# Macaron block (MoE, Mamba-2 mixer, MoE) on one core: the routed experts' second bias as two fp32r passes over stacked router weights

## The chip, the cores and the metric

One NeuronCore of a Trainium2 chip runs the whole program. The metric is the device time of one execution in microseconds.

## The reference

The input u is 8 sequences x 512 tokens x 128 features. Three residual layers follow one another:

```python
x = x + 0.5 * ffn(layernorm(x))
x = x + mamba(layernorm(x))
x = x + 0.5 * ffn(layernorm(x))
```

The feed-forward layer has 64 routed experts (hidden size 32, the best 8 per token) and 2 shared experts (hidden size 256):

```python
probs = softmax(xf @ router_w + router_b)
tw, ti = top_k(probs, 8);  tw = tw / sum(tw)
def body(acc, p):                       # for each expert e
    W1, B1, W2, B2, e = p
    h = silu(xf @ W1 + B1) @ W2 + B2
    cw = sum(where(ti == e, tw, 0.0), axis=-1)
    return acc + cw[:, None] * h, None
out = routed + sum over the shared experts of (silu(xf @ W1 + B1) @ W2 + B2)
```

cw is the router weight of an expert for a token, and is zero for all but 8 experts. The part of the sum that the change is about is the sum over the experts of cw * B2, the second bias: a product of a 64 x 512 matrix of router weights with the 64 x 128 matrix b2.

## The kernel before

**Runs and slots.** A run is one feed-forward layer of one sequence: 16 runs r = 0 to 15, side 0 (first layer) and side 1 (third) interleaved by the table `RUNS`. Each run has 20 blocks of 128 hidden units, 4 of the shared experts and then 16 of the routed ones (4 experts a block). Every engine walks the same list of slots n, one block each: run r has the slots 20 r to 20 r + 19. In a slot TensorE does `up` (block n, three fp32r passes that make up an fp32 product: L376 to L378), then its share of the mixer and of the router at that slot, then `down` (L390, one fp32 matmul, 128 x 128 by 128 x 512) of the block three slots earlier, which adds to `acc_ps`. ScalarE applies silu (L544), VectorE multiplies by the gates (L705) for routed blocks. `up` writes to one of three banks, and waits until the bank of three slots earlier has been read.

**The mixer** of sequence b (`anchor(b)` = 31 + 30 b, about 50 slots long) is woven in at fixed slots (`MT`). Two of its steps, exp at anchor + 10 and decays at anchor + 18, need other function tables on ScalarE.

**The router** of a run happens at fixed slots relative to the run's first (`ROUTER`, by class of run): statistics of x (VectorE L719, L724), GpSimd's rstd and shift (L918 to L925), the normalized x (ScalarE L550, r_xn), its transposes (TensorE L358), logits, exp, top 8 (VectorE L739 to L748), GpSimd's L943 and L949. L949 writes `cwq`, the router weights of 128 tokens: four blocks of 32 columns (one for each q, expert = 4 j + q), of which 16 are used. The rest was set to zero once, by the memset L1011. At slot `cwT` TensorE transposes cwq (L358), and ScalarE copies the result to `weights` (L576): 128 partitions x 512 tokens, with experts on 4 x 16 of the partitions and zeros on the others.

**The gates.** SyncE's `rows_out` (L309) sends the four groups of 16 partitions of `weights` to `gate_rows` in DRAM, a DMA each. `gate_in` (L318) then brings each routed block's four rows back, broadcast over 32 partitions each, four DMAs a block, into a ring of four gates. SyncE's queue holds nothing else but the stores of x.

**The bias.** In `down`, behind block k = `SHARED` = 4, L394 adds the bias: `b2q` (128 x 128, b2 in the same padded order, part of `small`) by `weights`, one fp32 matmul for each run.

An fp32r operand has to be written as fp32r by an engine; ScalarE's copy rounds it, and `x - rounded(x)` is its low part (as for `xn_hi` and `xn_lo`, L565 and L934).

Of the kernel before, what the change touches and what calls it, by code (L numbers as in the profile page):

```python
# [50 lines left out]
LAG = 3  # L51
W1_CHUNK = 4
# [30 lines left out]
WT = dict(hi=[-15, -13, -13, -9, -9], lo=[-14, -12, -12, -8, -8], mixer=9, mixer_lo=10)  # L83
# [130 lines left out]
def tensors(nc, ctx):  # L214
# [40 lines left out]
    m.cwq = sb("cwq", [P, 2, TPB, 4, 32])  # L255
# [37 lines left out]
    "consts", "cwq_zeroed", "w1_hi", "w1_lo_dve", "w1_lo_pool", "win_hi", "win_lo", "a_exp", "a_neg", "half_sb2",  # L293
# [3 lines left out]
    "r_stats", "r_moments", "r_var", "r_neg_mean", "r_rstd", "r_shift", "r_xn", "r_xT", "xn_hi", "xn_lo", "weights",  # L297
# [48 lines left out]
def tensor_program(pe, nc, m, s):  # L346
# [347 lines left out]
def vector_program(dve, nc, m, s):  # L694
# [13 lines left out]
    def router(r, rel):  # L708
# [32 lines left out]
        if rel == STEPS[r]["rest"]:  # L741
# [171 lines left out]
def pool_program(pool, nc, m, s):  # L913
# [97 lines left out]
    nc.gpsimd.memset(m.cwq[:, :, :, :, :], 0.0).then_inc(s["cwq_zeroed"], 1)  # L1011
    pool.wait_ge(s["cwq_zeroed"], 1)
# [37 lines left out]
def packed(inputs):  # L1050
# [9 lines left out]
    b2q = np.zeros((4, 32, D), np.float32)  # L1060
    b2q[:, 0:E // 4] = f["b2"].reshape(E // 4, 4, D).transpose(1, 0, 2)
# [3 lines left out]
        f["router_w"], b2q.reshape(P, D), f["W_out"].reshape(D, 2, P).transpose(2, 1, 0).reshape(P, 2 * D)], axis=1)  # L1065
# [23 lines left out]
```

## Time and profile before

| | us |
|---|---|
| median of 3 runs (lowest, highest) | 742.63 (742.18, 743.33) |
| the profiled execution | 742.61 |
| its span from first to last instruction | 740.9 |
| TensorE matmuls busy | 713.8 (96%) |
| VectorE, ScalarE, GpSimd busy | 444.6, 456.2, 267.2 |
| L394, the bias: 32 instructions (16 matmuls), mean 601 ns each | 16.6 |
| L949, cwq: 64 instructions, mean 332 ns | 19.3 |

A matmul's record is longer than the time that it takes from the stream, since one starts while the one before drains: times between starts are the measure. An fp32 matmul shows as two records (x2). Idle time of an engine is given with what ended it. Times in a timeline count from the start of the span.

### The profile page before, as it was taken

The numbers are of one execution on the slowest core, as the hardware profiler recorded it, in microseconds if no ns is written. First come the engines' busy times: TensorE is split into PE (matmuls) and PEld (weight loads), VectorE is DVE, ScalarE is ACT, GpSimd is POOL, SyncE is SP. The second block draws the span as 40 slices with busy tenths as digits, with TensorE's granted clock in tenths as the row PEclk, the third lists the DMA queues.
The fourth block names the chain that finished last, engine by engine and source line by source line (L and its number), as shares of the span: only waits on it lengthen the run. The fifth ranks groups of instructions, "written<-read, shape, count | busy, mean of one in ns | idle before, by whom it ended". The sixth has DMA issues, their size and how long they took to land.

```text
span 740.9 us, 10715 instructions
## 1 busy us (share of the span) xinstructions
PE 713.8 (96%) x3024; PEld 478.1 (65%) x3024; DVE 444.6 (60%) x1177; ACT 456.2 (62%) x833; POOL 267.2 (36%) x460
## 2 busy tenths in 40 slices
PE   6899999998999999989999999999999999999997
PEld 5556656765676667656766676567666756666663
DVE  3254576568476766674865766568666675664432
ACT  5556677657656765776577556855775577445542
POOL 4212152536251543263423543444425253422100
PEclk8999999999999999999999999999999999999999
DMA  7354433333233243423522333324232433343553
GB/s 292 89 143 118 129 90 116 83 91 92 80 106 108 64 107 79 115 81 82 129 79 87 87 100 102 101 79 110 71 93 82 105 99 94 111 109 102 134 142 100
DMA packets 53707, 77.47 MB, mean 105 GB/s; under 512 B 17808, under 2 KB 17936, under 8 KB 53264
## 3 DMA queue, kind: packets, MB, share of 16 engines
q1 hardware_dynamic: 53360, 76.49, 37.0%
q8 instruction: 25, 0.41, 0.2%
q10 hardware_dynamic: 288, 0.29, 0.2%
q14 instruction: 34, 0.28, 0.1%
HBM read 72.51 MB, written 4.19 MB: 104 GB/s over the span
## 4 chain that ended last, share of the span: by engine, by line
PE 74%; POOL 9%; DVE 5%; ACT 5%; SPq 3%; DMA 2%; issue 2%; DVEq 0%; POOLq 0%; ACTq 0%
PE acc_ps L390 29%; PE up_ps L376 8%; PE up_ps L377 8%; PE up_ps L378 8%; PE d_ps L512 4%; PE b_ps L358 3%; SPq L318 2%; POOL seg_hi L961 2%; POOL seg_lo L963 2%; PE acc_ps L394 2%; PE b_ps L409 2%; PE a_ps L503 2%; PE a_ps L494 1%; PE d_ps L508 1%; ACT L596 1%
## 5 line engine op out<-in xcount | busy, mean ns | idle before, releaser
L390 PE MATMUL acc_ps<-hidden,w 128*128 128x512 f32 x640 | 326.7, 596 | 1.5 <-DVE hidden L705 1.5
L705 DVE TENSOR_TENSOR hidden<-up_ps,gates 128x512 f32<-128x512 f32 x256 | 174.2, 687 | 202.0 <-ACT up_ps L544 154.3
L544 ACT ACTIVATE up_ps<-up_ps,small 128x512 f32<-128x512 f32 x256 | 166.7, 658 | 182.8 <-PE up_ps L378 182.1
L376 PE MATMUL up_ps<-xn_hi,w_hi 128*128 128x512 f32 x320 | 243.7, 761 | 4.2 <-DVE hidden L705 2.5
L390 PEld LDWEIGHTS acc_ps<-hidden,w 128*128 128x128 f32 x640 | 110.3, 190 | 26.0 <-issue 7.4
L377 PE MATMUL up_ps<-xn_lo,w_hi 128*128 128x512 f32 x320 | 126.8, 396 | 0.0
L378 PE MATMUL up_ps<-xn_hi,w_lo 128*128 128x512 f32 x320 | 126.4, 395 | 0.0
L376 PEld LDWEIGHTS up_ps<-xn_hi,w_hi 128*128 128x128 f32 x320 | 60.8, 190 | 82.9 <-issue 57.9
L377 PEld LDWEIGHTS up_ps<-xn_lo,w_hi 128*128 128x128 f32 x320 | 60.8, 190 | 69.1 <-issue 68.4
L378 PEld LDWEIGHTS up_ps<-xn_hi,w_lo 128*128 128x128 f32 x320 | 60.3, 188 | 14.4
L544 ACT ACTIVATE hidden<-up_ps,small 128x512 f32<-128x512 f32 x64 | 43.1, 687 | 26.8 <-PE up_ps L378 26.1
L961 POOL TENSOR_TENSOR seg_hi<-dA_hi,upto 128x512 fp32r<-128x512 f32 x32 | 33.3, 1040 | 24.3 <-DVE dA_lo L792 24.3
L934 POOL TENSOR_TENSOR xn_lo<-r_xT,xn_hi 128x512 fp32r<-128x512 f32 x16 | 20.5, 1282 | 58.0 <-ACT xn_hi L565 58.0
L975 POOL TENSOR_TENSOR dx_after<-tok,dt_after 128x256 f32<-128x256 f32 x24 | 15.1, 628 | 70.8 <-ACT tok L649 70.6
L990 POOL TENSOR_SCALAR mean_sq<-sum_sq 128x1 f32<-128x1 f32 x32 | 7.2, 225 | 81.1 <-ACT square L656 80.8
L836 DVE TENSOR_TENSOR cb_mask<-tok,upto 128x128 f32<-128x128 f32 x32 | 16.3, 508 | 33.1 <-ACT tok L649 33.1
L802 DVE SCALAR_TENSOR_TENSOR gate_chan<-d_ps,small,gate_chan 128x511 f32<-128x511 f32 (+2 forms) x48 | 35.7, 743 | 0.6
L512 PEld LDWEIGHTS d_ps<-dx,mix 128*128 128x128 f32 x256 | 33.3, 191 | 2.8 <-issue 1.3
L550 ACT ACTIVATE r_xn<-x_res,r_shift,r_rstd 128x128 f32<-128x128 f32 x64 | 26.3, 483 | 13.7 <-POOL r_shift L925 13.7
L963 POOL TENSOR_TENSOR seg_lo<-dA_lo,upto 128x512 fp32r<-128x512 f32 x32 | 33.3, 1040 | 0.0
L512 PE MATMUL d_ps<-dx,mix 128*128 128x64 f32 x256 | 32.3, 269 | 0.0
L839 DVE TENSOR_TENSOR mix<-seg,cb_mask 128x512 f32<-128x512 f32 x32 | 29.5, 921 | 1.1
(184 smaller groups left out, 1087.7 us busy)
## 6 DMA issues: line engine op xcount, KB each, us to landing
gates<-gate_rows SPq DMA_DIRECT2D x1024, 64.0 KB, 2.0
gate_rows<-weights SPq DMA_DIRECT2D x64, 32.0 KB, 1.7
out_x<-x_res SPq DMA_DIRECT2D x8, 256.0 KB, 2.3
x_res<-in_x SPq DMA_DIRECT2D x1, 1536.0 KB, 14.0
w<-in_w SPq DMA_DIRECT2D x1, 1280.0 KB, 10.4
gate_chan<-in_w SPq DMA_DIRECT2D x1, 1024.0 KB, 7.8
x_res<-in_x SPq DMA_DIRECT2D x2, 256.0 KB, 7.2
seg<-in_win SPq DMA_DIRECT2D x1, 386.0 KB, 10.8
```

What stands on the lines that cost most here:

```text
L376: nc.tensor.matmul(o, wh, m.xn_hi[:, r % 2, :], start=True, stop=False)
L377: nc.tensor.matmul(o, wh, m.xn_lo[:, r % 2, :], start=False, stop=False)
L378: nc.tensor.matmul(o, wl, m.xn_hi[:, r % 2, :], start=False, stop=True).then_inc(s["up_ready"], 1)
L390: nc.tensor.matmul(m.acc_ps[:, :], m.w2[:, k * P:(k + 1) * P], m.hidden[:, n % RING, :], start=k == 0, stop=k == BLOCKS - 1).then_inc(s["d ...
L512: last = nc.tensor.matmul(d_ps[:, h * HD:(h + 1) * HD], m.mix[:, t % 2, h, :], m.dx[:, t % 2, h * HD:(h + 1) * HD], start=True, stop=True)
L544: nc.scalar.activation(o if is_routed(n) else m.hidden[:, n % RING, :], o, ACT.Silu, bias=m.small[:, C_B1 + block_of(n):C_B1 + block_of(n) ...
L550: last = nc.scalar.activation(o[:, t, :], m.x[:, b, t * D:(t + 1) * D], ACT.Identity, bias=shift[:, t:t + 1], scale=rstd[:, t:t + 1])
L705: nc.vector.tensor_tensor(m.hidden[:, n % RING, :], m.up_ps[n % UP_BANKS][:, :], m.gates[:, g % GATE_RING, :], ALU.mult).then_inc(s["gated ...
L802: nc.vector.scalar_tensor_tensor(m.chan[:, c, back:], m.bank[bank][:, 0:SEQ - back], m.conv_w[:, c, TAPS - 1 - back:TAPS - back], m.chan[: ...
L839: nc.vector.tensor_tensor(m.mix[:, t % 2, :, :], m.seg[:, t, :, :], m.cb_mask[:, t % 2, :].unsqueeze(1).to_broadcast([P, NH, P]), ALU.mult ...
L961: nc.gpsimd.tensor_tensor(m.seg_hi[:, t, :, :], m.dA_hi[:, t, :].bitcast(F32).unsqueeze(2).to_broadcast([P, NH, P]), upto, ALU.mult)
L963: nc.gpsimd.tensor_tensor(m.seg_lo[:, t, :, :], m.dA_lo[:, t, :].bitcast(F32).unsqueeze(2).to_broadcast([P, NH, P]), upto, ALU.mult).then_ ...
```

## The change

`weights` gets another layout: the 64 experts (order q, j) on partitions 0 to 63, and the same 64 once more on 64 to 127, since GpSimd writes each weight twice into `cwq`. A new tile `weights_r` (fp32r) is made of it: ScalarE rounds all 128 partitions (slot cwT + 1), then VectorE replaces partitions 64 to 127 by what the rounding left (slot cwT + 2). b2 is stacked twice, and split once into `b2_hi` (rounded, ScalarE, slot 0) and `b2_lo` (the rest, VectorE, slot 1). The bias is then two fp32r matmuls over `weights_r`, with b2_hi and with b2_lo, behind block `B2_AT` = 8 instead of 4. `rows_out` is one DMA of 64 partitions instead of four of 16. The memset of cwq and its wait are gone.

```diff
+B2_AT = SHARED + 4
-WT = dict(hi=[-15, -13, -13, -9, -9], lo=[-14, -12, -12, -8, -8], mixer=9, mixer_lo=10)
+WT = dict(hi=[-15, -13, -13, -9, -9], lo=[-14, -12, -12, -8, -8], b2=0, b2_lo=1, mixer=9, mixer_lo=10)
...
+for step in STEPS:
+    step.update(weights_hi=step["cwT"] + 1, weights_lo=step["cwT"] + 2)
...
-    m.cwq = sb("cwq", [P, 2, TPB, 4, 32])
+    m.cwq = sb("cwq", [P, 2, TPB, 2, E])
...
     def rows_out(r):
         sp.wait_ge(*done(s["weights"], r))
-        for q in range(EPB):
-            sp.dma_start(m.gate_rows[r % 2, q, :, :], m.weights[q * HE:q * HE + ROUTED, r % 2, :]
-                         ).then_inc(s["rows_out"], 16)
+        sp.dma_start(m.gate_rows[r % 2, :, :, :].rearrange("q j n -> (q j) n"), m.weights[0:E, r % 2, :]
+                     ).then_inc(s["rows_out"], 16)
...
         if j == 0:
-            sp.wait_ge(s["rows_out"], (r + 1) * EPB * 16)
+            sp.wait_ge(s["rows_out"], (r + 1) * 16)
...
-        if k == SHARED:
-            pe.wait_ge(*done(s["weights"], r))
-            nc.tensor.matmul(m.acc_ps[:, :], m.b2q, m.weights[:, r % 2, :], start=False, stop=False)
+        if k == B2_AT:
+            if r == 0:
+                pe.wait_ge(*done(s["b2_lo"], 0))
+            pe.wait_ge(*done(s["weights_lo"], r))
+            nc.tensor.matmul(m.acc_ps[:, :], m.b2_hi[:, :], m.weights_r[:, r % 2, :], start=False, stop=False)
+            nc.tensor.matmul(m.acc_ps[:, :], m.b2_lo[:, :], m.weights_r[:, r % 2, :], start=False, stop=False)
...
+        if rel == STEPS[r]["weights_hi"]:
+            nc.scalar.activation(m.weights_r[:, r % 2, :], m.weights[:, r % 2, :], ACT.Copy
+                                 ).then_inc(s["weights_hi"], 1)
...
+    def b2_hi():
+        act.wait_ge(s["small_in"], 16)
+        nc.scalar.activation(m.b2_hi[:, :], m.b2, ACT.Copy).then_inc(s["b2_hi"], 1)
...
+        if rel == STEPS[r]["weights_lo"]:
+            dve.wait_ge(*done(s["weights_hi"], r))
+            nc.vector.tensor_tensor(m.weights_r[E:, p, :], m.weights[E:, p, :], m.weights_r[E:, p, :].bitcast(F32),
+                                    ALU.subtract).then_inc(s["weights_lo"], 1)
...
+        if n == WT["b2_lo"]:
+            dve.wait_ge(*done(s["b2_hi"], 0))
+            nc.vector.tensor_tensor(m.b2_lo[:, :], m.b2, m.b2_hi[:, :].bitcast(F32), ALU.subtract
+                                    ).then_inc(s["b2_lo"], 1)
...
                 last = nc.gpsimd.tensor_tensor(
-                    m.cwq[:, p, t, :, 0:E // 4], m.probs[:, p, t, :].rearrange("p (j q) -> p q j", q=4),
-                    m.top_inv[:, p, t:t + 1].unsqueeze(2).to_broadcast([P, 4, E // 4]), ALU.mult)
+                    m.cwq[:, p, t, :, :].rearrange("p u (q j) -> p u q j", q=EPB),
+                    m.probs[:, p, t, :].rearrange("p (j q) -> p q j", q=EPB).unsqueeze(1
+                                                                          ).to_broadcast([P, 2, EPB, ROUTED]),
+                    m.top_inv[:, p, t:t + 1].unsqueeze(2).unsqueeze(3).to_broadcast([P, 2, EPB, ROUTED]), ALU.mult)
...
-    nc.gpsimd.memset(m.cwq[:, :, :, :, :], 0.0).then_inc(s["cwq_zeroed"], 1)
-    pool.wait_ge(s["cwq_zeroed"], 1)
```

In the changed file the bias is L399 and L400, rounding L586, the subtraction L766, cwq L972, rows_out L312, gate_in L321, `up` L379 to L381, `down` L393, silu L550 and the gates' product L720.

What it does to the order, on three engines. TensorE in run 3, around its blocks 4 to 8 (slot 71 is the up block that ends with the third row; up0_ps, up1_ps, up2_ps are the three banks). Before, with no bias in this stretch:

```order
L376 MATMUL up2_ps<-xn_hi,w1_hi 128x512
L377 MATMUL up2_ps<-xn_lo,w1_hi 128x512
L378 MATMUL up2_ps<-xn_hi,w1_lo 128x512
L494 MATMUL a_ps<-wout,yT 128x128 x2
L437 MATMUL c_ps<-xT_hi,wc_hi 128x512
L438 MATMUL c_ps<-xT_lo,wc_hi 128x512
L439 MATMUL c_ps<-xT_hi,wc_lo 128x512
L390 MATMUL acc_ps<-hidden,w2 128x512
L376 MATMUL up0_ps<-xn_hi,w1_hi 128x512
L377 MATMUL up0_ps<-xn_lo,w1_hi 128x512
L378 MATMUL up0_ps<-xn_hi,w1_lo 128x512
L390 MATMUL acc_ps<-hidden,w2 128x512
```

and now:

```order
L379 MATMUL up2_ps<-xn_hi,w1_hi 128x512
L380 MATMUL up2_ps<-xn_lo,w1_hi 128x512
L381 MATMUL up2_ps<-xn_hi,w1_lo 128x512
L500 MATMUL a_ps<-wout,yT 128x128 x2
L443 MATMUL c_ps<-xT_hi,wc_hi 128x512
L444 MATMUL c_ps<-xT_lo,wc_hi 128x512
L445 MATMUL c_ps<-xT_hi,wc_lo 128x512
L393 MATMUL acc_ps<-hidden,w2 128x512
L399 MATMUL acc_ps<-weights_r,b2_hi 128x512
L400 MATMUL acc_ps<-weights_r,b2_lo 128x512
L379 MATMUL up0_ps<-xn_hi,w1_hi 128x512
L380 MATMUL up0_ps<-xn_lo,w1_hi 128x512
L381 MATMUL up0_ps<-xn_hi,w1_lo 128x512
L393 MATMUL acc_ps<-hidden,w2 128x512
```

The two bias passes stand at the end of slot 71, behind its down block; the fp32 bias had stood four slots earlier.

VectorE at slots 77 to 79, in the router of run 4, after the change (logits and peak belong to run 5):

```order
L720 TENSOR_TENSOR hidden<-up2_ps,gates 128x512
L745 TENSOR_TENSOR logits<-b_ps,rows 128x256
L750 TENSOR_REDUCE peak<-logits 128x4
L720 TENSOR_TENSOR hidden<-up0_ps,gates 128x512
L766 TENSOR_TENSOR weights_r<-weights,weights_r 64x512
L720 TENSOR_TENSOR hidden<-up1_ps,gates 128x512
```

The subtraction is new; before, the second and the third L720 of this piece (then L705) followed each other.

SyncE at the border of two runs, after the change:

```order
L321 DMA gates<-gate_rows 32x512 x64
L312 DMA gate_rows<-weights 64x512
L321 DMA gates<-gate_rows 32x512 x64
```

Before, four DMAs of 16 partitions stood in the place of the one of 64.

## Rows read from the trace of the kernel before

**Rows 1.** The page: busy us (share) x instructions; TensorE's granted clock in 40 slices.
```profile
PE 713.8 (96%) x3024; PEld 478.1 (65%) x3024; DVE 444.6 (60%) x1177; ACT 456.2 (62%) x833; POOL 267.2 (36%) x460
...
PEclk8999999999999999999999999999999999999999
```

**Rows 2.** The waits by engine: who waited for whom, us in total, times, longest.
```profile
DVE hidden L705 <- DMA gates<-gate_rows: 38.2, 27, 8.6
...
PE b_ps L358 <- POOL cwq L949: 4.1, 5, 0.9
```

**Rows 3.** TensorE's timeline, run 15: start us, length us, instruction.
```profile
719.21 0.40 PE L378 MATMUL up_ps<-xn_hi,w_lo 128*128 128x512 f32 x1
719.44 1.02 PE L390 MATMUL acc_ps<-hidden,w 128*128 128x512 f32 x2
...
720.53 0.39 PE L377 MATMUL up_ps<-xn_lo,w_hi 128*128 128x512 f32 x1
```

**Rows 4.** TensorE's timeline, run 6, the bias and what follows.
```profile
301.63 1.02 PE L394 MATMUL acc_ps<-weights,small 128*128 128x512 f32 x2
...
302.72 0.40 PE L377 MATMUL up_ps<-xn_lo,w_hi 128*128 128x512 f32 x1
```

**Rows 5.** Timeline of the first cluster, run 3.
```profile
166.20 0.66 ACT L544 ACTIVATE up_ps<-up_ps,small 128x512 f32<-128x512 f32 x1 [0.49 <-PE up_ps L378]
...
172.02 0.20 POOL L918 TENSOR_SCALAR r_var<-r_moments 128x4 f32<-128x4 f32 x1 [5.10 <-DVE r_moments L724]
...
175.70 0.63 PE L358 MATMUL b_ps<-ident,r_xn 128*128 128x128 f32 x4 [0.64 <-ACT r_xn L550]
...
178.69 1.16 POOL L949 TENSOR_TENSOR cwq<-probs,top_inv 128x64 f32<-128x64 f32 x4
...
180.00 0.63 PE L358 MATMUL b_ps<-ident,cwq 128*128 128x128 f32 x4 [0.86 <-POOL cwq L949]
```

**Rows 6.** GpSimd's groups by line (busy us, mean ns, idle before), then cwq in run 3.
```profile
L949 POOL TENSOR_TENSOR cwq<-probs,top_inv 128x64 f32<-128x64 f32 x64 | 19.3, 332 | 1.7
...
L938 POOL TENSOR_TENSOR logits<-logits,peak 128x256 f32<-128x256 f32 x16 | 9.8, 615 | 45.2 <-DVE peak L735 45.2
...
L925 POOL TENSOR_TENSOR r_shift<-r_neg_mean,r_rstd 128x4 f32<-128x4 f32 x16 | 3.2, 203 | 2.3
...
L1002 POOL MEMSET minus_half<- 128x4 f32 x1 | 0.1, 102 | 0.3 <-POOLq L1078 0.3
...
133.54 1.16 POOL L949 TENSOR_TENSOR cwq<-probs,top_inv 128x64 f32<-128x64 f32 x4
...
136.02 0.60 PE L358 MATMUL b_ps<-ident,cwq 128*128 128x128 f32 x4
```

**Rows 7.** Timeline of the start: weights sent, gates fetched, first product.
```profile
21.42 1.73 SPq L309 DMA_DIRECT2D gate_rows<-weights  x4
...
24.42 5.87 SPq L318 DMA_DIRECT2D gates<-gate_rows  x13
...
27.98 0.69 DVE L705 TENSOR_TENSOR hidden<-up_ps,gates 128x512 f32<-128x512 f32 x1 [8.63 <-DMA gates<-gate_rows]
```

**Rows 8.** DMA issues: form, KB each, median us to landing.
```profile
gate_rows<-weights SPq DMA_DIRECT2D x64, 32.0 KB, 1.7
out_x<-x_res SPq DMA_DIRECT2D x8, 256.0 KB, 2.3
```

**Rows 9.** Timeline of the end: the last down block.
```profile
735.05 1.12 PE L390 MATMUL acc_ps<-hidden,w 128*128 128x512 f32 x2 [0.82 <-DVE hidden L705]
```

**Rows 10.** ScalarE's rounding as a group; L839 (ns min/median/max).
```profile
L565 ACT ACTIVATE xn_hi<-r_xT 128x512 fp32r<-128x512 f32 x16 | 9.9, 621 | 0.1
...
L839 DVE TENSOR_TENSOR mix<-seg,cb_mask x32: 691/985/989, 122.2 to 654.6; 128x512 f32<-128x512 f32 x32
```

**Rows 11.** Timeline behind the first cluster, slots 78 and 79.
```profile
184.68 0.66 ACT L544 ACTIVATE up_ps<-up_ps,small 128x512 f32<-128x512 f32 x1 [1.25 <-PE up_ps L378]
...
187.03 0.69 DVE L705 TENSOR_TENSOR hidden<-up_ps,gates 128x512 f32<-128x512 f32 x1 [0.71 <-ACT up_ps L544]
```

More of the change, by code:

```diff
@@ L237, in tensors @@
     m.router_w = m.small[:, C_RW:C_B2]
-    m.b2q = m.small[:, C_B2:C_WOUT]
+    m.b2 = m.small[:, C_B2:C_WOUT]
+    m.b2_hi, m.b2_lo = sb("b2_hi", [P, D], F32R), sb("b2_lo", [P, D], F32R)
     m.xn_hi, m.xn_lo = sb("xn_hi", [P, 2, SEQ], F32R), sb("xn_lo", [P, 2, SEQ], F32R)
-    m.weights = sb("weights", [P, 2, SEQ])
+    m.weights, m.weights_r = sb("weights", [P, 2, SEQ]), sb("weights_r", [P, 2, SEQ], F32R)
     m.gates = sb("gates", [P, GATE_RING, SEQ])
@@ L292 @@
     "rows_in", "small_in", "w1_shared_in", "w1_routed_in", "w2_in", "win_in", "x0_in", "x1_in", "x_in",
-    "consts", "cwq_zeroed", "w1_hi", "w1_lo_dve", "w1_lo_pool", "win_hi", "win_lo", "a_exp", "a_neg", "half_sb2",
+    "consts", "b2_hi", "b2_lo", "w1_hi", "w1_lo_dve", "w1_lo_pool", "win_hi", "win_lo", "a_exp", "a_neg", "half_sb2",
     "up_ready", "silu_done", "gated", "down_done", "ffn_y", "x_updated", "stored",
@@ L296 @@
     *[f"{bank}_{end}" for bank in "abcd" for end in ("ready", "read")],
-    "r_stats", "r_moments", "r_var", "r_neg_mean", "r_rstd", "r_shift", "r_xn", "r_xT", "xn_hi", "xn_lo", "weights",
+    "r_stats", "r_moments", "r_var", "r_neg_mean", "r_rstd", "r_shift", "r_xn", "r_xT", "xn_hi", "xn_lo", "weights", "weights_hi", "weights_lo",
     "logits", "peak", "shifted", "probs", "top", "rest", "top_sum", "top_inv", "top_probs", "cwq",
@@ L414, in router @@
             pe.wait_ge(*done(s["cwq"], r))
-            transposed(b_ps, [m.cwq[:, r % 2, t, :, :].rearrange("p q j -> p (q j)") for t in range(TPB)],
+            transposed(b_ps, [m.cwq[:, r % 2, t, :, :].rearrange("p u e -> p (u e)") for t in range(TPB)],
                        s["b_ready"])
@@ L684, in scalar_program @@
                 w1_hi(c)
+        if n == WT["b2"]:
+            b2_hi()
         if n == WT["mixer"]:
@@ L1059, in packed @@
     win = np.concatenate([win[0:ZW], win[ZW + CB * P:], win[ZW:ZW + CB * P]], axis=0).T
-    b2q = np.zeros((4, 32, D), np.float32)
-    b2q[:, 0:E // 4] = f["b2"].reshape(E // 4, 4, D).transpose(1, 0, 2)
+    b2 = f["b2"].reshape(ROUTED, EPB, D).transpose(1, 0, 2).reshape(E, D)
     small = np.concatenate([
@@ L1064, in packed @@
         f["conv_w"].reshape(CB, P, TAPS).transpose(1, 0, 2).reshape(P, CB * TAPS),
-        f["router_w"], b2q.reshape(P, D), f["W_out"].reshape(D, 2, P).transpose(2, 1, 0).reshape(P, 2 * D)], axis=1)
+        f["router_w"], np.concatenate([b2, b2], axis=0), f["W_out"].reshape(D, 2, P).transpose(2, 1, 0).reshape(P, 2 * D)], axis=1)
     rows = np.concatenate([f["router_b"], f["dt_bias"], f["A_log"], f["D_param"]]).reshape(1, N_ROWS)
```

## The prediction

> **What bounds the kernel now.** I read the page's busy times first: TensorE is busy 713.8 of 740.9 us at nearly full clock, every other engine 62% or less [rows 1]. Second the waits by engine: TensorE has few, and two kinds matter here, five waits for GpSimd's router weights (L949, 4.1 us together) and none for the bias matmul itself; VectorE idles 38.2 us for the gates' DMAs, mostly early and late [rows 2]. So time taken out of TensorE's stream counts at full size except (a) where a chain on other engines sets TensorE's pace, and (b) in the first and last run, where SyncE's queue does. Third the timelines, to find those places.
>
> **The bias matmul on TensorE.** One pass of the fp32r kind follows the next after 0.23 us (719.21 to 719.44). An fp32 matmul is two instructions: L390 starts at 719.44, and L377, which has one pass (L376) ahead of it, at 720.53, so the pair takes 1.09 - 0.23 = 0.86 us [rows 3]. The bias matmul L394 takes the same: 302.72 - 301.63 - 0.23 = 0.86 us [rows 4]. After the change it is two fp32r passes, 0.46 us. They still stand between an fp32 pair and an fp32r pass, so no new kind of transition arises. Saving: 0.40 us in each of 16 runs. For run 0 it counts nothing (below), and run 15's stands in the end term: 14 x 0.39 = **-5.5 us**.
>
> **Its new place.** The bias moves four down blocks later. In runs 3, 6, 9 and 12 that matters. ScalarE's L544 at 166.20 waits for TensorE's pass L378 of slot 71; from there a chain runs without TensorE: ScalarE's two table loads and exponentials, VectorE's statistics, GpSimd from 172.02 to 179.85 with hardly a gap, and TensorE waits 0.64 us for r_xn at 175.70 and 0.86 us for cwq at 180.00 [rows 5]. Three more clusters like it stand at 318 to 324, 462 to 468 and 606 to 612 us. Before, the 0.86 us of the bias lay four slots earlier, ahead of the chain's root, on the path. Now its 0.46 us comes at the end of slot 71, behind the root, and goes into the 0.64 us of waiting. So there the whole 0.86 us is won, 0.46 us more than above: 4 x 0.46 = **-1.8 us**.
>
> **GpSimd's cwq.** It writes each expert's weight twice, 128 elements an instruction instead of 64; four instructions a run. 64 elements take 332 ns, a tiny operation (4 elements) 203 ns, 256 elements (L938) 615 ns [rows 6]. The slope of L949's own kind is (332 - 203) / 60 = 2.1 ns an element, that of L938 1.6 ns. I take 2.0 ns: +0.125 us an instruction, **+0.5 us** a run. Bounds: nothing, if the cost lies in the instruction and not in its elements; twice the row, +0.33 us an instruction or +1.3 us a run, if the pattern with one more dimension costs as much again per element. In the four clusters TensorE waits for just this (0.86 us at 180.00, POOL busy up to it), so 4 x 0.5 = **+2.0 us**. In the other runs but 0 and 1, cwq ends over 1 us before its transposes (134.70 against 136.02 in run 3 [rows 6]) and the growth hides. Run 1's transposes start at once behind cwq, in the stretch that the gates pace: +0.2 us is left.
> A rule against it: the Trainium skill, "GPSIMD Engine Reference", section 7, "Performance pitfalls for Q7 kernels", has a source step of over 8 bytes cost about 2.9 cycles an element instead of 1.9, and L949 reads every fourth number. The rows lean that way, 2.1 ns against L938's 1.6 ns; what a higher rate still would make of the time is rival 3.
>
> **rows_out on SyncE.** Four DMAs of 32 KB become one of 128 KB. An issue costs 0.46 us (13 in 5.87 us), so the queue gets 3 x 0.46 = 1.4 us back in each run [rows 7]. The transfer is longer: 32 KB land after 1.7 us, 256 KB after 2.3 us [rows 8]; I take +0.4 us for 128 KB (bounds 0 and +0.6). Net 1.0 us earlier gates. This counts only where gates pace TensorE. Run 0: weights, rows_out at 21.42, first gates issued at 24.42, VectorE idle 8.63 us until 27.98, and then issue behind issue as long as run 0 lasts [rows 7]; there the bias saving turns into waiting and the queue's own gain is what is left: -1.0 + 0.5 (cwq) = **-0.5 us**. Run 15: the last downs wait for gated blocks, up to 0.82 us [rows 9]; its own bias saving (0.39) or the queue's gain (1.0) shows, whichever chain is later. I take **-0.7 us**.
>
> **What the added work hides behind.** ScalarE's rounding (like L565, 621 ns) and VectorE's subtraction come once a run. Between 691 and 985 ns I take 0.8 us for the latter, the range of L839, which also reads two SBUF tiles [rows 10]. For run 4, right behind a cluster, the rounding fits into the 1.25 us that ScalarE waits at 184.68 and the subtraction (0.8 us) about fills the 0.71 us of idling ahead of L705 at 187.03 [rows 11]; other classes have as much or more. If that cover were gone, L705 would come later by what sticks out, and behind it TensorE's next up block. Behind the subtraction nothing but L705 queues on VectorE, and the bias waits for it some ten slots later. I cost both at nothing, bound 0.3 us in four runs. b2_hi and b2_lo (a 128 x 128 copy and subtraction) fall in slots 0 and 1, ahead of the gates' wait of 8.63 us: nothing. The memset of cwq ran before GpSimd had anything to do: nothing.
>
> **Sum.** -5.5 - 1.8 + 2.0 + 0.2 - 0.5 - 0.7 = -6.3 us. I keep 0.3 us for the cover that may stick out: -6.0. The profiled execution took 742.61 us (span 740.9), the median of the runs is 742.63, so the difference is nil: **736.6 us**.
>
> **Rivals.**
> 1. *GpSimd's longer cwq costs its upper bound.* 1.3 us instead of 0.5: 4 x 0.8, and the start 0.7 more: 740.5 us. For it: GpSimd's 4-dimensional pattern has no row. Against: a broadcast of a like kind (L938) is cheap. Chance 0.12.
> 2. *The wait doesn't swallow the bias passes.* If the cluster's root lay behind slot 71 (VectorE's state, say), the 0.46 us would stay in the path: 738.4 us. Against: the idle of 0.49 us before 166.20 that L378 ends [rows 5]. 0.12.
> 3. *Strided reading is dearer than the slope shows.* L949 reads every fourth number, L938 each one. If the fixed part of an instruction is as small as the 102 ns of a four-column memset [rows 6], L949's elements cost (332 - 102) / 64 = 3.6 ns, so +0.23 us an instruction and +0.9 us a run: 4 x 0.4, and 0.4 at the start, 738.6 us. For it: L949's slope over L938's; against: the tiny tensor operation's 203 ns. 0.07.
> The rule of the Trainium skill in the part on cwq is of this kind.
> 4. *Slower.* The subtraction L766 on VectorE reads two SBUF tiles. Such an operation takes 985 ns instead of 691 where GpSimd is at work [rows 10]; if it lands between L705 and the next block in every run and each time TensorE's ring of three banks is empty, the full 0.985 us is paid 16 times: 15.8 - 6.0 gives 752.4 us. It decides from 0.38 us a run on. Against: VectorE idles 0.7 us or more just there [rows 11]. 0.06.
> The Trainium skill, "SBUF — State Buffer", section "SBUF: two separate sides", has VectorE operations with two SBUF inputs and GpSimd shut each other out for a whole instruction; the two lengths of L839 agree with that.
> 5. *Nothing to see.* The freed 0.39 us come back as waits of TensorE for ScalarE, VectorE or gates, since all of them are paced within a block: the -5.5 falls away and only queue and cluster terms stay, about -0.5: 742.0 us. Against: between clusters TensorE shows hardly any wait [rows 2]. 0.08. It is also what would show if the two passes took 0.43 us each.
> The forecast itself has 0.55.
>
> **Numbers.** A measurement of this kernel can tell some 0.2%, 1.5 us, from no change; faster means under 741.1 us. The forecast, rivals 1 to 3 lie there (rival 1 narrowly, a fifth of it not): 0.84. Rival 5 and the rest of 1: 0.10. Slower, rival 4: 0.06. The forecast's own range: cwq at its lower bound gives 2.5 us more, the end 0.3 more, so 733.8; upwards rivals 1 and 2. Range 733.5 to 740.5 us, with rivals 4 and 5 left out.
>
> **What would show it.** L399 and L400 with 0.23 us from start to start; TensorE's busy time down by some 6 us; the waits of L358 for r_xn in the four clusters shorter by about 0.46 us, those for cwq longer by 0.5 us (3.4 us in the four become 5.4); L972 at about 450 ns (under 350 or over 600 would refute the term); the first L720 at 27.5 us or so; the first gates' issue 1 us closer to weights; no new wait of TensorE for L720 behind L766. A new row of waits on L399 for weights_lo would refute the placing, and ups waiting for L720 by 6 us or more would make rival 5 or 4 true.

## The result, and the profile after

The changed kernel takes 740.44 us, median of 8 runs (739.07 to 743.71), against 742.97 (742.01 to 743.71) for the kernel before beside it: ratio 0.9972, 95% interval 0.9961 to 0.9984. It is faster, by 2.5 us, where 6.0 were forecast. The profiled execution took 740.2 us (span 738.4), 2.4 less than that of before.

Its busy times:

```profile
PE 709.1 (96%) x3024; PEld 477.7 (65%) x3024; DVE 457.4 (62%) x1194; ACT 465.2 (63%) x850; POOL 275.7 (37%) x459
```

TensorE has 4.7 us less work [rows 1], where some 6 were forecast. The groups by line (busy us, mean ns, idle before):

```profile
L972 POOL TENSOR_TENSOR cwq<-probs,top_inv 128x128 f32<-128x128 f32 x64 | 27.3, 459 | 1.7
...
L399 PE MATMUL acc_ps<-weights_r,b_hi 128*128 128x512 f32 x16 | 12.7, 792 | 0.0
L766 DVE TENSOR_TENSOR weights_r<-weights,weights_r 64x512 fp32r<-64x512 f32 x16 | 12.1, 757 | 0.6
...
L586 ACT ACTIVATE weights_r<-weights 128x512 fp32r<-128x512 f32 x16 | 10.0, 626 | 0.0
```

cwq went from 332 to 459 ns an instruction [rows 6], the +0.125 us of the forecast. L399 includes what is left of the fp32 pair ahead of it; L400 follows after 0.23 us. The waits by engine:

```profile
PE b_ps L361 <- POOL cwq L972: 7.3, 6, 1.4
...
PE a_ps L509 <- POOL dx_after L1000: 1.5, 7, 0.2
PE b_ps L415 <- ACTq L569: 0.9, 1, 0.9
```

The waits for cwq grew from 4.1 to 7.3 us [rows 2], and the last two entries are of another kind. Where they act shows a comparison of the two timelines block by block: the start of each block's last up pass in the kernel before is subtracted from its start here. The shift that each run adds (us, minus is faster):

```
run                     forecast  changed  e5_before_moved  e3_cwq64  e9_before_cwq128
0                        -0.5      +1.05    +1.37            -0.14     +1.10
1                        -0.2      +0.46    +0.78            +1.06     -0.33
2, 5, 8, 11, 14 (sum)    -1.95     -2.22    -0.10            -2.20     -0.07
3, 6, 9, 12 (sum)        -1.4      -1.18    -3.42            -3.46     +3.78 (one fall of the clock, 1.6)
4, 7, 10 (sum)           -1.2      +0.31    +1.38            +0.29     -0.05
13                       -0.4      -0.38    +0.01            -0.39      0.00
15 and the end           -0.7      -0.48    -0.34            -1.05     +0.41
kept for the cover       +0.3
sum                      -6.0      -2.44    -0.32            -5.9      +4.84
```

Block by block the steps (changes of the shift from one block to the next) are sharp: in nearly every run -0.86 us where the fp32 bias stood and +0.46 where the two passes stand. In runs 4, 7 and 10 the block behind the first step gives +0.47 back, and run 1 gives back 1.15 two blocks on. In runs 3, 6, 9 and 12 the +0.46 is followed by -0.45 (absorbed in the wait for r_xn) and then by +0.54 (cwq). A single execution's start varies: the first block alone is between 0.93 us earlier and 0.97 later than in the profile of before, so the run 0 line means little within 1 us.

Behind the removed bias of run 4, the changed kernel's TensorE:

```profile
205.88 0.39 PE L381 MATMUL up_ps<-xn_hi,w_lo 128*128 128x512 f32 x1
206.49 0.67 PE L509 MATMUL a_ps<-dx_after,tok 128*128 128x256 f32 x2 [0.22 <-POOL dx_after L1000]
```

The same place in the kernel before:

```profile
204.59 1.02 PE L394 MATMUL acc_ps<-weights,small 128*128 128x512 f32 x2
204.91 0.61 POOL L975 TENSOR_TENSOR dx_after<-tok,dt_after 128x256 f32<-128x256 f32 x1
...
206.14 0.59 PE L503 MATMUL a_ps<-dx_after,tok 128*128 128x256 f32 x2
```

After the change 0.61 us lie between 205.88 and 206.49, where passes follow one another at 0.23; with 0.08 us that the pair of L509 takes longer this is the step of 0.47. dx_after starts on GpSimd at 205.73, behind the mixer's rstd and shift, 3.24 us after VectorE's statistics (202.49) that begin this chain; before, it was 3.25 us (201.66 to 204.91). The chain begins ahead of the place where the bias stood. So the saving did not move it, and the 0.86 us of the fp32 bias had covered its last part. Run 1, four instructions of two engines:

```profile
69.80 1.65 ACT L556 ACTIVATE xn<-x_res,shift,rstd 128x128 f32<-128x128 f32 x4 [3.18 <-POOL shift L948]
...
71.35 0.57 ACT L567 ACTIVATE r_xT<-b_ps 128x512 f32<-128x512 f32 x1
72.04 0.66 ACT L550 ACTIVATE up_ps<-up_ps,small 128x512 f32<-128x512 f32 x1
72.07 1.08 PE L415 MATMUL b_ps<-small,r_xT 128*128 128x64 f32 x8 [0.91 <-ACTq L569]
```

The logits wait for r_xT, which queues on ScalarE behind xn. The subtraction had also gone in ahead of router statistics on VectorE (58.12 us, while the gates paced it). The first cluster and the start:

```profile
175.98 0.63 PE L361 MATMUL b_ps<-ident,r_xn 128*128 128x128 f32 x4 [0.18 <-ACT r_xn L556]
...
180.81 0.63 PE L361 MATMUL b_ps<-ident,cwq 128*128 128x128 f32 x4 [1.40 <-POOL cwq L972]
```

```profile
20.75 1.08 PE L361 MATMUL b_ps<-ident,cwq 128*128 128x128 f32 x4 [1.23 <-POOL cwq L972]
...
21.87 0.60 ACT L582 ACTIVATE weights<-b_ps 128x512 f32<-128x512 f32 x1 [1.43 <-PE b_ps L361]
...
22.49 0.50 SPq L312 DMA_DIRECT2D gate_rows<-weights  x1
...
24.79 4.53 SPq L321 DMA_DIRECT2D gates<-gate_rows  x10
...
28.17 0.69 DVE L720 TENSOR_TENSOR hidden<-up_ps,gates 128x512 f32<-128x512 f32 x1 [7.95 <-PE acc_ps L393]
```

0.64 - 0.46 = 0.18 us for r_xn, as foreseen, and 0.86 + 0.54 = 1.40 for cwq [rows 5]. At the start rows_out goes out at 22.49 instead of 21.42 and the first gates 2.30 us behind it instead of 3.00 [rows 7]: the queue gained 0.7 us and the chain ahead of it lost 1.07. The first product comes at 28.17 instead of 27.98, where 27.5 was forecast. The windows (length, busy times of five engines, granted clock, DMA share, GB/s) show the second level of the clock there:

```profile
20.70:22.00 1.30, 1.25 (x5) 1.25 (x6) 0.00 (x0) 0.13 (x1) 1.22 (x3) 0.50 0.00 0
22.00:26.50 4.50, 4.50 (x8) 2.16 (x7) 0.00 (x0) 3.21 (x7) 0.40 (x2) 0.51 0.20 55
```

That is 1.2 instead of 2.4 GHz; TensorE had idled 2.22 us ahead of 18.56 and then these 1.23. The transposes took 1.08 us instead of 0.63.

### The profile page after: what moved, and what is told of

Its sections match the earlier page's. It is cut to its first block, busy times and chain, and to the rows that moved or that the text cites. A ratio compares the mean times of both kernels' runs of the same rounds, so it can differ in the third digit from the quotient of the medians.

```text
span 738.4 us, 10700 instructions
## 1 busy us (share of the span) xinstructions
PE 709.1 (96%) x3024; PEld 477.7 (65%) x3024; DVE 457.4 (62%) x1194; ACT 465.2 (63%) x850; POOL 275.7 (37%) x459
## 4 chain that ended last, share of the span: by engine, by line
PE 68%; POOL 11%; DVE 6%; ACT 5%; SPq 5%; issue 2%; DMA 2%; DVEq 0%; POOLq 0%; ACTq 0%
PE acc_ps L393 26%; PE up_ps L380 7%; PE up_ps L381 7%; PE up_ps L379 7%; SPq L321 5%; PE d_ps L518 4%; PE b_ps L361 3%; POOL seg_hi L986 2%; POOL seg_lo L988 2%; PE b_ps L415 2%; PE a_ps L509 2%; PE a_ps L500 2%; DVE hidden L720 1%; PE d_ps L514 1%; DMA gates<-gate_rows 1%
## 5 line engine op out<-in xcount | busy, mean ns | idle before, releaser
L393 PE MATMUL acc_ps<-hidden,w 128*128 128x512 f32 x640 | 327.4, 597 | 1.6 <-DVE hidden L720 1.6
L720 DVE TENSOR_TENSOR hidden<-up_ps,gates 128x512 f32<-128x512 f32 x256 | 174.3, 687 | 190.2 <-ACT up_ps L550 141.3
L550 ACT ACTIVATE up_ps<-up_ps,small 128x512 f32<-128x512 f32 x256 | 167.2, 657 | 171.5 <-PE up_ps L381 170.6
L379 PE MATMUL up_ps<-xn_hi,w_hi 128*128 128x512 f32 x320 | 238.1, 744 | 3.9 <-ACT hidden L550 2.2
L393 PEld LDWEIGHTS acc_ps<-hidden,w 128*128 128x128 f32 x640 | 110.6, 191 | 26.5 <-issue 8.0
L381 PE MATMUL up_ps<-xn_hi,w_lo 128*128 128x512 f32 x320 | 126.3, 395 | 0.0
L379 PEld LDWEIGHTS up_ps<-xn_hi,w_hi 128*128 128x128 f32 x320 | 60.7, 190 | 79.4 <-issue 54.9
L381 PEld LDWEIGHTS up_ps<-xn_hi,w_lo 128*128 128x128 f32 x320 | 60.2, 188 | 14.4
L550 ACT ACTIVATE hidden<-up_ps,small 128x512 f32<-128x512 f32 x64 | 43.1, 687 | 22.5 <-PE up_ps L381 21.7
```

The source lines that it names most:

```text
L379: nc.tensor.matmul(o, wh, m.xn_hi[:, r % 2, :], start=True, stop=False)
L381: nc.tensor.matmul(o, wl, m.xn_hi[:, r % 2, :], start=False, stop=True).then_inc(s["up_ready"], 1)
L393: nc.tensor.matmul(m.acc_ps[:, :], m.w2[:, k * P:(k + 1) * P], m.hidden[:, n % RING, :], start=k == 0, stop=k == BLOCKS - 1).then_inc(s["d ...
L550: nc.scalar.activation(o if is_routed(n) else m.hidden[:, n % RING, :], o, ACT.Silu, bias=m.small[:, C_B1 + block_of(n):C_B1 + block_of(n) ...
L720: nc.vector.tensor_tensor(m.hidden[:, n % RING, :], m.up_ps[n % UP_BANKS][:, :], m.gates[:, g % GATE_RING, :], ALU.mult).then_inc(s["gated ...
```

## The experiments

Medians, each beside runs of the kernel before (742.8 to 743.0):

```
changed                740.44   e7_doubled          740.44   e13_after_late_cwT   742.91
e1_old_place           741.01   e8_no_bias          740.16   e14_before_late_cwT  752.81
e2_mixed_place         740.13   e9_before_cwq128    748.54   e15_all              741.12
e3_cwq64               736.74   e10_best            734.47   e16_after_fill       741.34
e4_both                735.19   e11_fill            735.51   e17_no_bias_fill     738.08
e5_before_moved        741.38   e12_one_cwq         733.92   e18_one_of_512       739.39
e6_four_dmas           740.73
```

**Place of the bias.** e1: `B2_AT = SHARED`.

> The changed kernel with its two bias passes back in the place of the old one (behind the down matmul of block 4 instead of 8). Theory P (place): the old fp32 bias matmul stood in a stretch where TensorE, without it, waits for a chain that began with the update of x (0.47 us in each of runs 4, 7 and 10, up to 1.15 us in run 1), and the new place stands in one where it is absorbed in runs 3, 6, 9 and 12 (0.45 us each). So here: slots 89, 149 and 209 lose nothing (-1.4 us), run 1 gains 0.3 to 1.1, the four clusters lose 4 x 0.45 = 1.8: about 740.0 us, 739.2 to 741.0. Rival G (the 0.47 us come from GpSimd's longer writing of cwq, whatever the place): runs 4, 7, 10 keep their wait, only the 1.8 is added: 742.2.

Measured 741.01 us (0.9972, 0.9961 to 0.9983). The median alone, 1.0 us over theory P and 1.2 under G, would not decide; the timeline does. Runs 4, 7, 10 shift by -0.30, -0.45, -0.42 instead of +0.19, +0.05, +0.07, run 1 by +0.06, and the clusters 6, 9 and 12 by +0.16 to +0.21 instead of -0.3. Run 3 lost 1.6 us more, at the lower clock. So theory P holds and G falls. In run 1 the old place saves 0.41 us and two blocks on 0.71 is given back, more than was saved.

e2: `if k == (B2_AT if r % 3 == 0 else SHARED):`

> The changed kernel with the two passes at block 8 in runs 0, 3, 6, 9, 12, 15 and at block 4 in the others. Theory P: keeps the absorption of the four clusters and takes back the waits of runs 4, 7, 10 (-1.4) and part of run 1 (-0.3 to -1.1): 738.2 us, 737.5 to 738.9. Rival G: nothing gained, 740.4.

Measured 740.13 us (0.9965), above the 737.5 to 738.9 of theory P. Its trace shows the 1.4 us and the 0.4 of run 1 won, and 1.6 us lost in run 12 at the lower clock. The median didn't get what the steps gave; with a shorter cwq (e4) it did.

e5: the kernel before with `if k == SHARED + 4:` ahead of L394.

> The kernel before with one edit: its fp32 bias matmul stands behind the down matmul of block 8 instead of block 4, nothing else. Theory P: the old place covered a wait of 0.47 us in each of runs 4, 7 and 10 and of 0.3 to 0.9 in run 1, which now show; in runs 3, 6, 9 and 12 the moved matmul is absorbed, up to the 0.64 us that TensorE waited for r_xn there. Sum -4 x 0.64 + 3 x 0.47 + 0.6 = -0.6: 742.4 us (741.8 to 743.0), with steps of +0.47 at slots 89, 149 and 209. Rival G (those waits come from GpSimd's longer cwq): no steps at those slots, 740.4.

Measured 741.38 us (0.9979, 0.9971 to 0.9988): moving alone gains 1.55. The steps at slots 89, 149 and 209 are +0.46, +0.45, +0.46 with cwq 64 wide, which excludes GpSimd's cwq as their cause. In run 1 0.64 us come back. I had the absorption too small: the clusters swallow all of the 0.86 us (steps of -0.85 to -0.87). In the first cluster of the kernel before, the last up pass ahead of the transposes of r_xn (175.70 [rows 5]) is

```profile
174.68 0.39 PE L378 MATMUL up_ps<-xn_hi,w_lo 128*128 128x512 f32 x1
```

and in e5 the two follow each other without a wait:

```profile
176.83 0.39 PE L378 MATMUL up_ps<-xn_hi,w_lo 128*128 128x512 f32 x1
177.06 0.60 PE L358 MATMUL b_ps<-ident,r_xn 128*128 128x128 f32 x4
```

From start to start 1.02 us became 0.23: the wait held 0.79 us, more than its 0.64 of idling, since the last pass still drains in the first part of it. The rest of the 0.86 is regained in the transposes and the block behind them; the wait for c_ps there is 0.48 us in both.

**The width of cwq.** e3:

```
-    m.cwq = sb("cwq", [P, 2, TPB, 2, E])
+    m.cwq = sb("cwq", [P, 2, TPB, E])
...
+            transposed(b_ps[0:E, :], [m.cwq[:, r % 2, t, :] for t in range(TPB)], s["b_ready"])
...
+            nc.vector.tensor_tensor(m.weights_r[E:, p, :], m.weights[0:E, p, :], m.weights_r[0:E, p, :].bitcast(F32),
```

> The changed kernel with GpSimd writing cwq 64 elements wide again; TensorE transposes 64 columns, ScalarE copies and rounds 64 partitions, and VectorE's subtraction reads partitions 0 to 63 and writes the low part to 64 to 127. Theory C (the longer cwq is what run 0 and run 1 lost, beside the four clusters): 4 x 0.54 = 2.2 off the clusters, 0.4 off run 1 and 0.5 to 1.2 off run 0: 737.0 us, 736.5 to 737.5; TensorE's first wait for cwq back to 0.7 us and its clock not lower from 20.7 on. Rival S (run 0's loss comes from the rounding and subtraction of b2 ahead of the first gates): only the clusters and run 1: 738.0.

Measured 736.74 us (736.12 to 737.88; 0.9919, 0.9907 to 0.9932), 3.7 us off the change. GpSimd and TensorE's wait in cluster one:

```profile
L971 POOL TENSOR_TENSOR cwq<-probs,top_inv 128x64 f32<-128x64 f32 x64 | 18.5, 320 | 1.7
```

```profile
179.68 0.60 PE L361 MATMUL b_ps<-ident,cwq 128*64 128x128 f32 x4 [0.85 <-POOL cwq L971]
```

The high and low part need not come from GpSimd twice: VectorE reads partitions 0 to 63 and writes 64 to 127. The median speaks for theory C (736.5 to 737.5) against S (738.0). I was wrong on the clock at the start: here too the transposes took 1.04 us.

e9, the kernel before with `m.cwq[:, p, t, :, :].rearrange("p q (u j) -> p q u j", u=2)` as output and both inputs broadcast over u.

> The kernel before with one edit: GpSimd writes each cwq 128 elements wide (the 64 values twice; the second bias has zero rows there, so the sums stay the same). Theory C: 4 x 0.54 in the clusters, 0.4 in run 1, 0.5 to 1.2 in run 0, and in some executions TensorE's clock falls behind the longer wait for cwq in a cluster, 1.6 us each time: 743.0 + 3.3 = 746.3 (745.6 to 747.5). Rival (the forecast's own price for the longer cwq, 2.5): 745.5.

Measured 748.54 us (747.44 to 749.07; ratio 1.0073): +5.6, over both theories. Its trace, the fastest of its five runs, has +0.53 to +0.55 in three clusters and 2.17 in the fourth, and +1.10 in run 0. The other four have a lower mean granted clock than it (0.988 to 0.990 against 0.992), so further falls may be in them; that is not shown. e4 has the edits of e2 and e3 together.

> Both of the two before: cwq 64 wide, and the mixed place. Theories P and C add up: 740.4 - 2.2 - 3.4 = 734.8 us (734.0 to 736.0). If run 1's chain is covered twice they add up to less, about 735.8; with P false 737.0.

Measured 735.19 us (734.87 to 735.69; 0.9895). The place is worth 1.55 us here, what the blocks' steps give: 1.4 in runs 4, 7 and 10 and 0.3 in run 1.

**A fall of the clock behind the wait.** e8 leaves L399 and L400 out and keeps their waits.

> The changed kernel with both bias passes left out of TensorE's work (the second bias of the routed experts is missing from the output); everything that prepares them stays. Theory A (absorption): each run gains the 0.46 us of the two passes, except runs 3, 6, 9 and 12, where TensorE then waits longer for r_xn, and run 0, which the gates pace: 11 x 0.46 = 5.1, so 735.3 us (734.9 to 735.8). Rival (they cost in all 16): 733.1.

Measured 740.16 us (737.53 to 741.45), a miss by 4.9: only 0.3 below the change, though the block steps are as theory A says (-0.46 in each run, +0.45 back in each cluster). Its second cluster on TensorE, and the granted clock around it:

```profile
322.13 0.71 PE L361 MATMUL b_ps<-ident,cwq 128*128 128x128 f32 x4 [1.39 <-POOL cwq L970]
322.63 1.92 PE L393 MATMUL acc_ps<-hidden,w 128*128 128x512 f32 x2
323.56 1.42 PE L379 MATMUL up_ps<-xn_hi,w_hi 128*128 128x512 f32 x1
324.77 0.63 PE L380 MATMUL up_ps<-xn_lo,w_hi 128*128 128x512 f32 x1
```

```profile
321.00:322.50 1.50, 0.37 (x4) 0.40 (x5) 1.47 (x4) 0.87 (x2) 1.50 (x4) 1.00 0.47 138
322.50:325.00 2.50, 2.50 (x7) 1.37 (x6) 2.50 (x4) 0.60 (x1) 2.50 (x4) 0.51 0.62 130
325.00:330.00 5.00, 5.00 (x23) 3.58 (x22) 3.08 (x7) 2.94 (x6) 1.59 (x2) 0.91 0.29 87
```

After 1.39 us of waiting the clock goes from 1.00 to 0.51 (1.2 GHz) and the blocks behind lose 1.6 us; run 9 has a second one. The waits of this length in runs 3 and 12 have none behind them.
The Trainium skill, "TensorE: Matmul & The Clock Gate", Part 1, gives 1.2 GHz for an idle and 2.4 GHz for a busy TensorE; the windows agree (0.51 and 1.00).

Another 2.0 us go at the end, where the last gates pace TensorE and what it saves turns into waiting: run 15 and the end shift by +1.51 here against the change's -0.48. There the clock is at 0.53 from 732 us on, and the last down block takes 1.89 us instead of 1.12:

```profile
731.91 1.89 PE L393 MATMUL acc_ps<-hidden,w 128*128 128x512 f32 x2 [0.83 <-DVE hidden L718]
```

Counted over all the traces here, for the longest wait in each of the four clusters:

```
wait in the cluster                            waits  falls of 1.6 us
0.57 or 0.83 to 0.86 us                        28     0
1.12 us (e18)                                   4     2
1.39 to 1.40 us                                28     5
1.71 to 1.77 us (e13, e14, e15)                12     5
1.40 filled by idle matmuls (e16, e17)          8     0
```

The sum of TensorE's waits in a cluster does not sort them: it is 1.98 us in the kernel before, with no fall, and 1.78 in e18, with two.

e13 moves cwT of the routers 4, 7, 10, 13 from -4 to -3 in the table; e14 does so in the kernel before, e15 in e12.

> The changed kernel with one edit: in runs 4, 7, 10 and 13 the transposes of cwq come one slot later, behind one block (a down and three up matmuls, 1.56 us) that stood behind their wait. Theory W (the longer cwq costs what it does because TensorE waits for it at its queue's head, 1.40 us each in the profile, and its clock falls behind that wait in some executions, 1.6 us each time): no wait for cwq in the four clusters and no fall of the clock there: 740.4 - 4 x 1.4 - about 0.8 = 734.0 us (733.5 to 736.0), with a spread of the runs under 2 us. Rival L (another chain that ends as late, VectorE's or ScalarE's, takes the wait's place): 738 to 740.4. Rival N (the spread has nothing to do with that wait): 734.8 with the same spread as before, 739.1 to 743.7 shifted.

> The kernel before with the same edit. Its wait for cwq is 0.86 us in each cluster. Theory W: 742.9 - 4 x 0.86 = 739.5 us (739.2 to 740.2). Rival L: 741.5 to 742.9.

> e12_one_cwq with the same edit. Its wait in each cluster is about 0.6 us, and the chain behind it is another one. Theory W: 733.9 - 4 x 0.6 = 731.5 us (731.0 to 732.4). Rival L: 733 or more.

Measured 742.91, 752.81 and 741.12 us: 2.5, 10 and 7 us worse. The wait moved, and grew:

```profile
182.56 1.10 PE L415 MATMUL b_ps<-small,r_xT 128*128 128x64 f32 x8 [1.72 <-ACTq L584]
```

The logits need bank b, which ScalarE frees after copying the weights out of it, and that copy now queues behind two silus. By the blocks' shift the four clusters cost 0.45 us more each in e13, and 1.0 us in e14 where no fall came, 2.6 where one did (3 of 4). That was rival L, further than I had put it.

e16 and e17: `for _ in range(5): nc.tensor.matmul(b_ps[:, 0:P], m.ones[:, :], m.ones[:, :], start=True, stop=True)` behind bank_free in each cluster.

> The changed kernel with five idle matmuls of 128 columns on TensorE, written into the bank that the transposes then overwrite, ahead of its wait for cwq in each of the four clusters (GpSimd's work and the end of the wait stay). Theory E (in some executions TensorE's clock falls behind a 1.40 us wait, 1.6 us each time; in the traces so far 5 of 28 such waits, and none of 24 of 0.85 us): the rest of the wait is about 0.6 us and no fall follows: median 739.6 us (739.0 to 740.2), no run above 741. Rival N (the spread has another cause): median and spread as they were, 740.4 and 739.1 to 743.7.

> e8_no_bias (both bias passes left out, so the second bias of the routed experts is missing from the output) with the same five idle matmuls in each cluster. Theory E: e8_no_bias' trace had two falls of the clock in the clusters, 3.2 us together, which hid what the passes cost; without them 737.2 us (736.5 to 737.8), about 2.5 below e16_after_fill. Rival N: 740.2, spread 737.5 to 741.5.

Measured 741.34 us (739.84 to 741.79) and 738.08 (736.82 to 738.80). The fillers could start only when bank b was free, 0.57 us on, and overran cwq:

```profile
179.18 1.38 PE L422 MATMUL b_ps<-ones 128*128 128x128 f32 x10 [0.56 <-ACTq L572]
180.40 0.60 PE L361 MATMUL b_ps<-ident,cwq 128*128 128x128 f32 x4
```

By the blocks' shift that costs 0.38 us a cluster, 1.5 us in all, so e16's median is some 0.6 us better than the change's plus this price. The spread went from 4.6 to 2.0 us and from 3.9 to 2.0, and between the two the bias passes are worth 3.3 us where e8 had shown 0.3. The remainder to theory A's 5.1 lies mostly at the end: run 15 and the end shift by +0.62 in e17 and by -0.76 in e16. Eight clusters without a fall prove little (at 5 in 28 that comes by chance one time in five), and e1 and e2 spread by no more than 2.1 us with the 1.40 us wait in place. Clearer is the mean granted clock of each execution: 0.986 to 0.990 in the eight of e8, 0.991 to 0.995 in the five of e17. So theory E is supported, and not shown; its absolute times were off, since it had every run of e16 under 741 and did not count the fillers' own price.

e18 writes cwq by two instructions of 256 elements, one for each u over all t.

> The changed kernel, its cwq as 128 elements wide as before, but written by two GpSimd instructions of 256 elements a run instead of four of 128. At the 734 ns of e12_one_cwq's instruction the two take 1.43 us against 1.70: 0.27 off each wait in the four clusters and off runs 0 and 1, and the wait of 1.12 us is followed by fewer falls of the clock: 740.4 - 1.6 - 0.4 = 738.4 us (737.6 to 739.4). Rival (nothing hangs on GpSimd's instructions): 740.4.

Measured 739.39 us (739.27 to 741.60), 1.05 below the change. Its wait is 1.12 us as worked out; the profiled run is the one of 741.6 and has two falls.

**The rest.** e6, four DMAs of 16 rows as before (`m.weights[q * ROUTED:(q + 1) * ROUTED, r % 2, :]`).

> The changed kernel with the rows of a run written by four DMAs of 16 rows again instead of one of 64. Theory: the first gates of run 0 are issued 0.7 us later and run 0 is paced by them, the other runs have their gates in time: 740.4 + 0.7 = 741.1 us (740.6 to 741.6). Rival (run 0 is paced by GpSimd's and TensorE's chain, the rows hide): 740.4.

Measured 740.73 (739.51 to 743.43): 0.3 us, under what the intervals tell apart; inconclusive. e7 repeats rounding and subtraction into spare tiles.

> The changed kernel with ScalarE's rounding of the weights done twice (the first into a spare tile) and VectorE's subtraction done twice. Theory K (both are covered, except in run 1, where the subtraction stands on VectorE ahead of the statistics of the next router): 0.3 to 0.7 us more, in run 1 alone: 741.0 us. Rival (each costs a share of its time in every run, 0.3 us a run): 745.

Measured 740.44 us, the change's median. In its timeline run 1 has 0.5 us more and run 4 0.2; elsewhere the cover holds. e10 is e4 with `STEPS[1].update(weights_lo=STEPS[1]["cwT"] + 4)`.

> Cwq 64 wide and the mixed place, as in e4_both, with VectorE's subtraction of run 1 two slots later, behind the statistics of run 2's router. Theory K: run 1's chain of x, statistics and xn no longer stands behind it: 0.3 to 0.7 us off e4_both's 735.2: 734.7. Rival (run 1 waits for the gates' transfers instead): 735.2.

Measured 734.47 us (734.29 to 735.25); run 1 shifts by +0.53 instead of +0.79. The subtraction still stood ahead of the statistics' last step there (57.76, against 58.47), so the 0.7 us given back stayed. e11 adds `keep_busy(6)` ahead of run 0's wait for cwq.

> e10_best with six idle matmuls of 128 columns on TensorE ahead of its wait for run 0's cwq. Theory (the lower clock behind that wait lengthens the transposes from 0.63 to 1.04 us and so delays the first gates): 0.3 to 0.5 off run 0: 734.1 us. Rival (run 0 is paced elsewhere, or the clock falls all the same): 734.5.

Measured 735.51 us: a miss, 1 us slower. The clock fell all the same (mean 0.69 from 19.3 to 21.2 us, 0.50 behind it), so the six took 1.9 us and pushed the transposes from 19.99 to 21.25. e12, over e10:

```
-            for t in range(TPB):
+            nc.gpsimd.tensor_tensor(
+                m.cwq[:, p, :, :].rearrange("p t (q j) -> p t q j", q=EPB),
+                m.probs[:, p, :, :].rearrange("p t (j q) -> p t q j", q=EPB),
+                m.top_inv[:, p, :].unsqueeze(2).unsqueeze(3).to_broadcast([P, TPB, EPB, ROUTED]), ALU.mult
```

> e10_best with run's cwq as one GpSimd instruction of 256 elements instead of four of 64. From 332 ns at 64 and 459 ns at 128: 2.0 ns an element and 205 ns fixed, so 256 elements take 0.72 us against 1.16 for the four. Theory: 0.44 us less in each wait of TensorE for cwq, four clusters and run 0: 734.5 - 2.2 = 732.3 us (731.9 to 732.8). Rival (another chain takes over in the clusters at once): 734.5; or one instruction costs the same per element as four: 734.5.

Measured 733.92 us (733.59 to 734.48; 0.9881, 0.9868 to 0.9894): 0.55 below e10 where 2.2 were expected, but 9 us under the kernel before and the best version here. Its groups:

```profile
L971 POOL TENSOR_TENSOR cwq<-probs,top_inv 128x256 f32<-128x256 f32 x16 | 11.8, 735 | 1.7
L362 PE MATMUL b_ps<-ident,cwq 128*64 128x128 f32 x64 | 9.7, 274 | 2.6 <-ACTq L569 2.3 <-POOL cwq L971 0.3
```

The price is as worked out (0.735 for 0.72), but only 0.24 of the 0.44 us show in a cluster: ScalarE's release of bank b, 0.57 us, takes the wait's place.

## Why the size was off

The ladder of medians, each step one experiment: moving the fp32 bias -1.55 (e5); two passes and one DMA -4.6 (e5 to e3); the wider cwq +3.7 (e3 to the change).

- **"14 x 0.39 = -5.5 us"**: the passes cost what I said (0.86 against 0.46), but the step failed in four of the 14 runs. In 4, 7 and 10 the bias had covered 0.47 us of a chain on VectorE and GpSimd, in run 1 0.64 us of one that ends on ScalarE (e5). That is 1.5 us of the miss in the three, shown by e1 and e5, and the larger part of the 0.65 in run 1. I had looked for waits in the profile of before and taken their absence for slack that wasn't there. A matmul on the path hides the wait behind it; it shows only when it is gone. For that the arrival of the next operands had to be compared with TensorE's time less the saving. The profile of before did hold a hint: the same pair of instructions waits in four other sequences of the mixer (132.0, 275.8, 419.8 and 563.5 us).

```profile
PE a_ps L503 <- POOL dx_after L975: 1.2, 4, 0.5
```

- **"4 x 0.46 = -1.8 us"**: right, -0.45 in each cluster; rival 2 is refuted.
- **"+0.5 us" of cwq a run**: the instruction was right (rivals 1 and 3 fall: 459 ns), the clusters nearly (0.54). The start was mis-sized: profiles with cwq 128 wide and the bias in have run 0 at +0.6 us in the mean (0.08 to 1.32, the change, e1, e2, e7, e13, e16), those with 64 (e3, e4, e10, e12) at -0.7, so it costs about 1.3 there, not 0.5. This is an estimate: with cwq 64 wide and nothing changed in run 0 but the place of the bias, e5 has +1.37 there. And the wider cwq lengthened TensorE's wait to where its clock may fall, a term I did not have. The whole was 2.7 in the forecast and 3.7 (e3) to 5.6 (e9) in the medians.
- **"rows_out -1.0"**: 0.7 in the trace, 0.3 in the medians, not resolved. With "the start -0.5" it made run 0 1.55 us too good in the profile.
- **"the end -0.7"**: the trace has -0.48 with run 15. The last gates set the end and TensorE's earlier arrival turned into longer waits (0.84 us at 732.62).
- **"I cost both at nothing"**: nothing in the median of e7, but run 1 pays about 0.5 us, more than the 0.3 kept. Of the 1.15 us given back there the cover is 0.64; the rest is there too with cwq 64 wide (e3, 1.17), with four DMAs (e6, 1.15) and without the bias passes (e8, 1.15), which leaves the rounding and the subtraction. Rival 4 is refuted by e7, rival 5 by the steps of -0.86 and +0.46, which stay in the other runs.

L766 has the two lengths that L839 had [rows 10]: 689 to 692 ns in twelve runs, in which GpSimd is idle, and 958 to 962 in four, in which GpSimd's L1002 or L1004 runs until 0.41 us into it. GpSimd at work is not enough: L839 of the kernel before keeps its 691 to 693 ns where L922, a GpSimd operation on four elements, runs until 0.86 us into it.
The Trainium skill, "SBUF — State Buffer", section "SBUF: two separate sides", has whichever of a VectorE operation with two SBUF inputs and a GpSimd operation starts first hold the other back for its whole length; the four long ones agree in kind, though they lose 0.27 us and not the 0.41, and the ones beside L922 do not agree.

cwq's reading of every fourth number costs (735 - 320) / 192 = 2.16 ns an element from 64 to 256 (e3, e12), against (615 - 203) / 252 = 1.63 ns for L938, which reads each one [rows 6].
The Trainium skill, "GPSIMD Engine Reference", section 7, would have 2.9 to 1.9 cycles there, a ratio of 1.5; the measured 1.3 leans the same way and less far.

What stays open: how much of the change's median falls of the clock are (e16 says about 0.6 us, its own price subtracted, though the change's kept trace has none in its clusters), what the median of e9 has beyond its trace, why one wait of the same length has a fall behind it and the next has none, and whether the four DMAs matter.

## To carry to other kernels

Before a piece of the busiest engine's work is cut or moved, compare what arrives from other engines just behind it with the time that the engine will have then: work on the path hides waits that the profile does not list there. A few tenths of a us on the engine that TensorE waits for can cost more than their length, since a longer wait may be followed by a stretch at half the clock. When the same data are wanted twice, look for the engine with slack to make the second copy, and for one large instruction instead of four small ones.

## Unexpected on the hardware

- Behind waits of 1.1 us and more TensorE's granted clock fell to 0.51 in 12 of 44 cases, 1.6 us each, and in none of 28 behind waits of up to 0.86 us, in the same four clusters.
- ScalarE's rounding takes the same at 64 partitions as at 128 (620 ns in e3, 626 in the change); half the partitions are no cheaper.
- The 128 KB DMA landed after 2.3 us (median), no sooner than the 256 KB ones [rows 8].
